# GpSimd gathers a group of edges when TensorE has summed the group two places in front of it, not three

## What was changed

The register that GpSimd compares with both semaphores starts one higher. The `idx` semaphore is started one higher as well, and SyncE's threshold on it with it, so both waits on `idx` stay what they were. The wait on `pass_` is for one more sum: group g is gathered when group g-2 has been summed, where it was g-3. Buffers, instructions and their order are the same.

```diff
--- before.py
+++ after.py
@@ -483,7 +483,7 @@
 
                 rev = it * -1 + (NI - 1)
                 sp.reg_mov(shelf_r, sp.snap((rev & (SHELF - 1)) * RING))
-                sp.wait_ge(S["idx"], it * RING + (RING + 1))
+                sp.wait_ge(S["idx"], it * RING + (RING + 2))
                 sp.wait_ge(S["lists"], it * 16 + 16 * len(SPANS))
                 sp.dma_start(lists_s[:, ds(sp.snap(shelf_r, min_val=0, max_val=(SHELF - 1) * RING), RING), :],
                              idx[ds(sp.snap(row_r, min_val=0, max_val=NI - 1) * RING, RING), :, :].rearrange("g p u -> p g u")
@@ -686,8 +686,8 @@
             nc.gpsimd.partition_all_reduce(extr_s[:, :], ext_s[:, :], P, RMAX).then_inc(S["extr"], 1)
             pool.wait_ge(S["xnst"], 16 * (NT // XCH))
             group = pool.alloc_register("group")
-            pool.reg_mov(group, 2 + PADG)
-            pool.sem_inc(S["idx"], RING + 1)
+            pool.reg_mov(group, 3 + PADG)
+            pool.sem_inc(S["idx"], RING + 2)
             pool.wait_ge(S["idxin"], 16 * RING)
 
             def gather_edges(b):
```

## The computation

```python
xn = _layernorm(x, axis=-1)                                        # 6250 x 256
msg_sum = jax.ops.segment_sum(xn[src], dst, num_segments=6250)     # 200000 edges, dst sorted
cnt = jax.ops.segment_sum(ones, dst, num_segments=6250)
mean = msg_sum / jnp.maximum(cnt, 1.0)[:, None]
gnn = relu(relu(mean @ W_l.T + b_l + xn @ W_r.T) @ W_ln.T + xn)
x = x + gnn + mix(xn)                                              # linear attention over all nodes, then an MLP
x = x + shared(layernorm(x)) + routed(layernorm(x))                # 8 experts, top 2 of them for each row
```

## The kernel as it stood

| what | value |
|---|---|
| time, median of 3 runs | 2580.08 us (2577.12 to 2580.29) |
| profiled execution, its own time | 2574.38 us |
| its span | 2572.6 us |
| busy: PE / ACT / DVE / POOL | 2140.1 / 1326.2 / 1113.4 / 1775.2 us |
| gathers (L698) | 1566 of 957 ns, 1498.9 us |
| granted TensorE clock, mean | 0.922 of full speed |

### Its profile

One profiled execution on the slowest core, in us unless ns is written; L12 is line 12 of the kernel. 1 busy time (PEld: TensorE's weight loads), 2 busy tenths in 40 slices (PEclk: granted clock), 3 DMA queues, 4 the chain that ended last, 5 costly groups with the idle time before them and its releaser, 6 DMA issues.

```text
span 2572.6 us, 61645 instructions
## 1 busy us (share of the span) xinstructions
PE 2140.1 (83%) x13164; PEld 1650.2 (64%) x13165; DVE 1113.4 (43%) x4350; ACT 1326.2 (52%) x2339; POOL 1775.2 (69%) x1786
## 2 busy tenths in 40 slices
PE   0788666677999999999999999999999765587879
PEld 0444345556777777777777777777777533476768
DVE  8555434444454454444444444444544323222221
ACT  4344245555666766576666665766566312122223
POOL 1477577777777777777777777777777777466710
PEclk9899778888999999999999999999999876798989
DMA  8333344444656666566656665666566643887733
GB/s 262 99 106 106 99 116 118 118 117 149 182 163 173 189 184 185 149 188 184 179 158 185 184 184 151 188 184 184 153 185 183 177 106 109 261 261 234 219 98 133
DMA packets 273590, 424.84 MB, mean 165 GB/s; under 512 B 76409, under 2 KB 202041, under 8 KB 272794
## 3 DMA queue, kind: packets, MB, share of 16 engines
q0 software_dynamic: 94880, 231.75, 32.6%
q1 hardware_dynamic: 171914, 183.06, 22.1%
q10 hardware_dynamic: 6384, 6.42, 0.7%
HBM read 380.61 MB, written 40.48 MB: 164 GB/s over the span
## 4 chain that ended last, share of the span: by engine, by line
PE 46%; issue 19%; DVE 11%; POOL 8%; DMA 6%; DVEq 6%; ACT 3%; ACTq 1%; POOLq 1%; SPq 0%
PE p_y L1952 8%; POOL region L698 6%; PE p_agg L1715 6%; PE p_h L1908 5%; DMA region<-xn_d,idx_s 5%; PE p_h L1941 4%; PE p_agg L1752 3%; PE p_y L1914 3%; PE p_h L2039 3%; DVEq L171 2%; PE p_a L2070 2%; PE p_t L1755 2%; PE p_h L2104 1%; PE p_a L1881 1%; PE p_a L1883 1%
## 5 line engine op out<-in xcount | busy, mean ns | idle before, releaser
L698 POOL DMA_INDIRECT region<-xn_d,idx_s x1566 | 1498.9, 957 | 605.4 <-issue 458.3
L1715 PE MATMUL p_agg<-region,winhot 128*32 128x258 f32 x3168 | 313.5, 419 | 92.1 <-DMA region<-xn_d,idx_s 89.8
L1143 DVE TENSOR_TENSOR late<-late,p_agg 128x258 f32 x218 | 92.2, 423 | 553.4 <-issue 356.2
L1952 PE MATMUL p_y<-region 128*128 128x256 f32 x1280 | 298.3, 386 | 24.6 <-ACT region L859 24.3
L1952 PEld LDWEIGHTS p_y<-region 128*128 128x128 f32 x1280 | 237.2, 190 | 84.0 <-ACT region L859 38.2
L877 ACT ACTIVATE work<-p_h,b1s_s 128x128 f32<-128x128 f32 x384 | 109.8, 368 | 345.9 <-PE p_h L1908 345.4
L1715 PEld LDWEIGHTS p_agg<-region,winhot 128*32 128x32 f32 x3168 | 117.7, 115 | 242.0 <-issue 192.3
L1752 PE MATMUL p_agg<-part_s,placehot 96*128 96x258 f32 x528 | 183.4, 431 | 92.1 <-DVE part_s L1208 68.5
L1941 PE MATMUL p_h<-wkv_s,region 128*128 128x256 f32 x960 | 228.6, 388 | 1.3 <-issue 1.1
L1941 PEld LDWEIGHTS p_h<-wkv_s,region 128*128 128x128 f32 x960 | 177.0, 191 | 39.6 <-issue 18.6
L1908 PEld LDWEIGHTS p_h<-xft_s,w1s_s 128*128 128x128 f32 x1536 | 193.4, 202 | 11.0 <-issue 9.0
(11 more groups left out here) (315 smaller groups left out, 3659.8 us busy)
## 6 DMA issues: line engine op xcount, KB each, us to landing
region<-in_w1p SPq DMA_DIRECT2D x60, 1024.0 KB, 6.3
region<-in_w2p SPq DMA_DIRECT2D x60, 1024.0 KB, 6.9
region<-xn_d,idx_s POOLq DMA_INDIRECT x1566
rows_s<-slot_d SPq DMA_DIRECT2D x40, 258.0 KB
region<-in_x SPq DMA_DIRECT2D x7, 896.0 KB, 13.0
xn_d<-region ACTq DMA_DIRECT2D x7, 896.0 KB, 4.1
rows<-in_x SPq DMA_DIRECT2D x49, 128.0 KB
xnr_s<-xn_d SPq DMA_DIRECT2D x49, 128.0 KB
```

The lines of the kernel that those rows point to most:

```text
L698: pool.indirect_dma_start(out=ring[b][:, u, 0:D], out_offset=None, in_=xn_d, in_offset=IND(ap=idx_s[:, b, u:u + 1], axis=0)).then_inc(s_ro ...
L1715: m = mm(p_win[j * WIN:(j + 1) * WIN, :], winhot[:, b % 2, PARTS[j][r], :], ring[b][:, PARTS[j][r], :], start=r == 0, stop=r == len(PARTS[ ...
L1952: m = mm(p_y[:, h, :], hid2_s[:, j, h * P:(h + 1) * P], w2p_s[0][:, j, :], start=j == 0 and h == 0, stop=j == KF - 1, skip_group_check=True)
```

## Timing with the edit

New time over old: 1.0119, so slower.

The kernel took 2607.56 us after the change (median of 8 runs, 2599.11 to 2613.4) against 2576.77 us before (10 runs, 2573.06 to 2581.33): a ratio of 1.0119, with a 95% interval of 1.0103 to 1.0134. It is 30.8 us slower, where 8 us slower was predicted.

A forecast was written before the change was run, and what follows sets the result against it. GpSimd's stream of gathers was taken to set the pace in the pair steps. 7.4 us of lead lost once, plus 0 to 4 us for late landings, less some 2 us: about +8 on 2580.08, so 2588 us, range 2579 to 2598.

The forecast's parts named there:

- Lost time of GpSimd is not won back: Pair steps: GpSimd's gathers set the pace, so time it loses before about 2200 us is not won back.
- The lead at the start of the pair steps, 7.4 us: Early pair steps: the new wait pushes a b=1 gather back by 7.4 us, lost once and carried to the end.
- the stretches ahead of the pair steps: Attention stage and tile steps: given no term, as the change was taken to act in the pair steps.
- Late landings, 0 to 4 us: Pair steps once the lead is gone: the wait binds only when late landings use up 1.0 us of room; 0 to 4 us.
- Two us back where the singles open: Opening of the singles: a gather moves away from the weight loads, giving some 2 us back.
- The other side: Singles: late gathers free the DMA engines for slot and weight loads, TensorE idles less, lead partly made up; about 2575 us.

## Looking back

### Why the prediction was right in direction and wrong in size

The prediction was 2588 us, 8 us slower, in a range of 2579 to 2598. The kernel took 2607.56 us, 30.8 us slower (ratio 1.0119, 1.0103 to 1.0134).

The edges are taken in groups, four to an iteration; b, from 0 to 3, is a group's place in it. Groups 3 to 27 are gathered in the attention stage, 28 to 67 in the tile steps (each of one tile of 128 nodes), and the later ones in the pair steps, which have a pair of tiles for one expert beside, and in the singles at the end, which are tiles of expert rows. The lead is how far GpSimd's gathers run ahead of TensorE's sums. "Late" means later than in the trace of the kernel before.

**The main cause.** GpSimd issues gathers nearly without a break and TensorE lives on the rows they bring; the wait for one more sum takes away the lead that hid the gathers' length and landing, in every stretch of the kernel and not in one. With the wait for one more sum in the attention stage alone the kernel took 9.0 us more, and with it everywhere behind that stage 20.3 us more: 29.3 of the 30.8 us. Of the 20.3 us, 16.0 come with the wait from the pair steps on alone, and 4.3 are left for the tile steps (by the medians; their intervals overlap). The largest single part is the wait of the gathers of b=1 in the pair steps and after: without it the kernel with two places from the pair steps on went from 2594.79 to 2579.92 us.

So the direction was right, and by the mechanism foreseen only in part. The prediction's terms, 7.4 us, plus 0 to 4, less 2, come to between 5.4 and 9.4 us and are all meant for the pair steps and singles, which alone cost 16.0 us; the other stretches were put at nothing.

**Lost time of GpSimd is not won back: held.** With two places in the attention stage alone the gathers were 8.5 us late at group 28, and 9.0 us late 197 groups later.

**The lead at the start of the pair steps, 7.4 us: held in the trace.** The prediction read that the gather of a group b=1 started 7.4 us before the end of the sum that it would have to wait for. At group 73 the gathers were 24.1 us late and TensorE's sums 15.9, so 8.2 us of lead were gone: the 7.4 us and 0.8 us from the end of a sum to the start of the gather that it releases. What this lead costs by itself stays open: the kernel in which only it should be lost (two places from the pair steps on, b=1 free of the wait) had a median 1.2 us above before.

**What was left out, the stretches ahead of the pair steps: the step that failed.** The prediction said that the change acts in the pair steps, took TensorE's times there as they were, and moved the gathers against them. But TensorE's sums were themselves 15.9 us late by then. In the attention stage the first gather waits for one more sum, and from group 4 on all are 6.7 to 7.0 us late. TensorE was quicker than the gathers there and had been eating a lead of 16.5 us down to 3.1 us, without one wait for rows in its list. Afterwards it waited 22.6 us for rows there. That a list of waits is empty showed only that the lead lasted, not that it was spare. At the stop between the stages one group fewer was issued ahead (group 30 was held, before it was group 31), and in the tile steps 7 of the 10 gathers of b=3 were held, by 7.1 us together, so that TensorE was 16.0 us late at group 67. These stretches, put at nothing, cost 9.0 us (the attention stage alone) and some 4.3 us (the tile steps).

**Late landings, 0 to 4 us: the second step that failed, by size.** Between groups 73 and 225 the gathers lost 35.3 - 24.1 = 11.2 us. The prediction read 1.0 us of room between the end of the sum of b=3 and the gather of b=1, from one pair of rows, and took all of it as usable. A start needs 0.8 us after the sum, so 0.2 us were left there; and the row was a roomy one, since over the 30 gathers of b=1 in groups 100 to 219 the median room in the trace before is 0.5 us. Three rows of the timeline after, where a gather of the pair steps was held the longest: the last gather instruction of b=0, the sum of b=3, and the first gather of b=1 that it released:

```profile
1978.74 0.95 POOL L698 DMA_INDIRECT region<-xn_d,idx_s  x1 [0.30 <-issue]
1979.79 1.07 PE L1715 MATMUL p_agg<-region,winhot 128*32 128x258 f32 x12 [2.12 <-DMA region<-xn_d,idx_s]
1981.68 0.94 POOL L698 DMA_INDIRECT region<-xn_d,idx_s  x1 [1.99 <-PE p_agg L1715]
```

The rows of this b=3 were issued by 1972.2 us; their sum began 7.6 us later, took 1.07 us and released the next gather 0.82 us after its end. GpSimd had only the 7.5 us of b=0 to issue in between and stood idle for 1.99 us instead of 0.30. From the end of b=3's gathers to the start of b=1's GpSimd needs 7.2 us of b=0 and two gaps of 0.3, 7.8 us in all; take away 1.07 and 0.82, and a sum that begins over 5.9 us after the gather's end holds GpSimd up. The median of that distance in the pair steps is 6.0 us before and 5.9 after, so this is the usual case and not the exception: in groups 77 to 224 of the trace after, 20 of 37 gathers of b=1 were held by over 0.1 us, by 12.1 us together, and no other gather was. The gathers of the other three places have either a scatter or an addition of GpSimd's in the distance, or a sum that comes earlier.

The section "DMA Instruction — SWDGE (GPSIMD)" in the page "Perfetto Trace Analysis" of the Trainium skill says that the profiler ends such an instruction when its descriptors are written and not when the data have moved. The trace agrees: the rows whose last instruction ended at 1972.2 us were still waited for until 1979.79.

**TensorE's clock, a term that the prediction did not have.** More than half of these 12.1 us, 6.9, stand at ten gathers whose sum of b=3 took 1.33 to 1.94 us and not 1.07. At each the granted clock was at its lower level, 1.2 GHz, for all or part of the sum, after TensorE had been idle for 2.5 to 5.0 us. An example is the sum of group 179, with a granted clock of 0.50 of full speed from 1681.1 to 1683.0 us; the gather of group 181 starts 0.82 us after its end, though the profile names the copy of a list:

```profile
1681.09 1.94 PE L1715 MATMUL p_agg<-region,winhot 128*32 128x258 f32 x12 [2.87 <-DMA region<-xn_d,idx_s]
...
1683.85 0.94 POOL L698 DMA_INDIRECT region<-xn_d,idx_s  x1 [1.20 <-DVE idx_s L1216]
```

With every sum at 1.07 us about 6 of the 12 us would be left (an estimate: from each held start the excess of its sum is taken off). The same shows on TensorE as a whole: from the sum of group 68 to that of group 225 the same products keep it busy for 1341.3 us before and 1354.8 us after, at a mean clock of 0.98 and 0.97, so 13.5 of the 18.5 us by which this stretch grew are busy time and only 5.0 are idle time. Before the change 7 of the 37 sums of b=3 were slow in this way and held nothing up. No kernel here keeps the wait and takes away the low clock, so how much of the loss the clock makes, and how much it only goes with, stays open.

**Two us back where the singles open, since a gather moves away from the weight loads: not shown.** The gather that stood at 2226.74 us before the change (group 244) moved to 2278.9, where its own sum moved by 33.5 us, and its rows were in time, as was foreseen. In the trace after the sums went from 36.1 us late at group 225 to 34.1 at the last, the 2 us foreseen; but with two places only from the pair steps on they went from 19.9 to 20.9, and with the loop only cut in two, where nothing should move, by 3.5 us. The term is smaller than what one trace differs from another.

**The other side, that later gathers would free the DMA engines for the loads and make up for it** with 2575 us: it did not happen in any kernel with two places, none of which was faster. TensorE's wait for the slot rows was 43.5 us before and 41.1 us after.

### What to carry to other kernels

When a change takes one place of lead from a stream of loads, follow the distance from load to use through every stretch, not only the one that looks tight: a consumer that is quicker than the loads can live on its lead for hundreds of microseconds without one wait in the profile. Work out the closed way round once (end of the load to start of its use, the use, the release, against the work that the loading engine has in between), with the release in it and the use at the lower clock too; where the two sides are within some tenths of a microsecond, ordinary differences in landing are charged every round and add up. A wait that was hardly seen to hold may gain little when it is loosened (2.8 us here) and still cost much when it is tightened (30.8 us).

### What the runs showed of the hardware

From the end of a sum on TensorE, as the profile models it, to the start of the gather that it released on GpSimd it took 0.8 us at the least and as the median of the b=1 gathers in groups 100 to 219 after the change, and 0.3 us lie between two gathers in any case. Where the weights are not being loaded a sum that waited for its rows began 2.2 us after the end of the group's last gather instruction (groups 6 to 8 after the change), and for b=3 in the pair steps 5.4 to 7.6 us after it, where two loads of 1024 KB run beside. The packets show the two together: from 1972 to 1974 us, right after the last gather instruction of group 211, the queue of the loads moved 0.68 MB and that of the gathers nothing, and from 1976 to 1979 us they moved 0.70 and 0.34 MB. GpSimd also has a scatter and an addition in its queue ahead of the gathers of b=3; no run here takes either them or the loads away. The section "Anatomy of one DMA — SWDGE (gpsimd) path" in the page "DMA: Bandwidth & Descriptors" of the Trainium skill has about 2.0 us of fixed time for such a DMA, with the writing of the descriptors in it. The 2.2 us, counted from the end of that writing, are near it; the 5.9 us that are the median in the pair steps are well above it.

The same sum over a window, 12 products, took 1.07 us at a granted clock of 1.00 and 1.94 us at 0.50, half of 2.4 GHz (groups 75 and 179 after the change).
